# Weight matrices with three neighbouring rows in a partition, and every third column in transposes and left-right products

### What is the reference?

```python
# L0: 12-head attention, scores masked by adj, q/k/v = x @ W + b
# L1: two layers of
u = einsum('bid,bjd->bij', h, h) / sqrt(384); a = softmax(u) * adj; attn = a / (sum(a) + 1e-10)
hl, hs, hr = h @ wl.T + bl, h @ ws.T + bs, h @ wr.T + br
ctx = (attn * upper) @ hl + diag(attn)[..., None] * hs + (attn * lower) @ hr
h = relu(layernorm(ctx) * g + beta)
# L2: 12-head attention with bias 2 * adj, q/k/v = x @ W.T, then out @ Wo.T + bo
# L3: two layers of
m_left, m_right = h @ W_left.T, h @ W_right.T
u = (h @ m_left.T) / sqrt(384) on and above the diagonal, (h @ m_right.T) / sqrt(384) below it
e = exp(u) * adj; ctx = (e / (sum(e) + 1e-10)) @ (h @ W_lin.T + b_lin)
h = relu(layer_norm(ctx) * ln_a + ln_b)
# after each of L0 to L3
x = layernorm(x + result)
```

### What does the change do?

All matrices but the output projection of L2 are laid with rows 3p, 3p+1 and 3p+2 in partition p, in place of rows p, 128+p and 256+p. One run of a load is then 4608 bytes in DRAM in place of three of 1536; the first matrix is still loaded in three pieces of one row for each partition. To match this, transposes of x and h take columns c, c+3, c+6, ... as chunk c, and the left-right products of L3 take their weights' columns i, i+3, i+6, ... as chunk i, so that the result's features lie in the order of h. The number of instructions and what they compute stay the same.

```diff
+def every_third(ap, c):
+
+    return ap.rearrange("p (d c) -> p c d", c=CH)[:, c, :]
...
-        sp.dma_start(place, mats[m].rearrange("(c p) n -> p c n", p=P)).then_inc(loaded, 16)
+        rows = "(c p) n -> p c n" if m == L2_O else "(p c) n -> p c n"
+        sp.dma_start(place, mats[m].rearrange(rows, p=P)).then_inc(loaded, 16)
...
     def load_first(c):
-        sp.dma_start(core.raw[:, 0, c, :], mats[0][c * P:(c + 1) * P, :]).then_inc(core.first_loaded[c], 16)
+        rows = mats[0].rearrange("(p c) n -> p c n", c=CH)
+        sp.dma_start(core.raw[:, 0, c, :], rows[:, c, :]).then_inc(core.first_loaded[c], 16)
...
         for c in range(CH):
-            mm = pe.transpose(ps[:, bank, c * P:(c + 1) * P], core.x[:, 2 * (k % PAIRS) + g, c * P:(c + 1) * P], ident[:, :])
+            mm = pe.transpose(ps[:, bank, c * P:(c + 1) * P], every_third(core.x[:, 2 * (k % PAIRS) + g, :], c), ident[:, :])
...
         for c in range(CH):
-            mm = pe.transpose(ps[:, bank, c * P:(c + 1) * P], src[:, c * P:(c + 1) * P], ident[:, :])
+            mm = pe.transpose(ps[:, bank, c * P:(c + 1) * P], every_third(src, c), ident[:, :])
...
-        cols = slice(i * P, (i + 1) * P)
         for side in range(2):
             wh, wl = weight_of(L3_W[s][side])
             mm = split_matmul(pe, ps[:, bank, side * 2 * P:(side + 1) * 2 * P], [
-                (wh[:, c, cols], wl[:, c, cols], core.hT_high[:, s, c, :], core.hT_low[:, s, c, :])
+                (every_third(wh[:, c, :], i), every_third(wl[:, c, :], i), core.hT_high[:, s, c, :], core.hT_low[:, s, c, :])
                 for c in range(CH)])
```

### What does the profiler show before the change?

The page is one execution under the profiler, slowest core; times in us unless marked ns, Lnnn a source line. Parts: engine busy times, 40 slices in busy tenths (PEclk is TensorE's granted clock), DMA queues, the critical chain, the costliest instruction groups (busy, mean ns, idle before and its releaser), DMA issues. The chain is left out here.

```text
span 407.4 us, 9388 instructions; the slowest of 8 cores (403.3 to 407.4 us)
## 1 busy us (share of the span) xinstructions
PE 388.0 (95%) x3192; PEld 358.7 (88%) x3192; DVE 290.7 (71%) x1069; ACT 232.3 (57%) x721; POOL 201.4 (49%) x303
## 2 busy tenths in 40 slices
PE   7899999999999999999999999999999999999980
PEld 7889998889998899899988899998999999999860
DVE  0564768558678768887999888968764746467786
ACT  1568986785722734231728888858774353444452
POOL 2400250741355644756476673360873462476786
PEclk9899999999999999999999999999999999999996
DMA  5991034002200000401006112112000000000012
GB/s 153 269 241 51 2 90 147 7 1 60 87 30 2 3 0 2 116 2 58 2 2 117 21 42 83 37 59 60 2 2 2 3 10 2 14 2 18 4 55 82
DMA packets 15215, 19.74 MB, mean 48 GB/s; under 512 B 1344, under 2 KB 15168, under 8 KB 15168
## 3 DMA queue, kind: packets, MB, share of 16 engines
q1 hardware_dynamic: 14736, 19.14, 17.0%
q10 hardware_dynamic: 432, 0.00, 0.1%
HBM read 17.57 MB, written 1.57 MB: 47 GB/s over the span
## 5 line engine op out<-in xcount | busy, mean ns | idle before, releaser
L1216 ACT ACTIVATE probs<-scores,neg_max 128x128 f32<-128x128 f32 x192 | 74.4, 393 | 13.0 <-DVE neg_max L1754 12.6
L103 PE MATMUL psum<-high,hT_low 128*128 128x384 f32 x192 | 69.8, 364 | 0.0
L104 PE MATMUL psum<-low,hT_high 128*128 128x384 f32 x192 | 64.9, 338 | 0.0
L105 PE MATMUL psum<-high,hT_high 128*128 128x384 f32 x192 | 64.8, 337 | 0.0
L1754 DVE CUSTOM_DVE_ANT_0 scores<-psum,edge_bias 128x128 f32<-128x128 f32 x192 | 43.0, 285 | 7.5 <-issue 4.3
L103 PE MATMUL psum<-xT_high,low 128*128 128x256 f32 x144 | 42.9, 298 | 2.1 <-DVE low L1698 1.7
L103 PE MATMUL psum<-hT_high,low 128*128 128x256 f32 x144 | 41.8, 290 | 0.6 <-DVE hT_low L1928 0.6
L2764 POOL TENSOR_TENSOR z<-z,gain 128x384 f32<-128x384 f32 x28 | 28.6, 1023 | 26.7 <-DVE z L1922 17.2
L105 PE MATMUL psum<-xT_high,high 128*128 128x256 f32 x144 | 40.9, 284 | 0.0
L1247 ACT ACTIVATE x<-y,y_shift,y_rstd 128x384 f32<-128x384 f32 x30 | 21.1, 705 | 34.8 <-POOL y_shift L2737 34.6
L104 PE MATMUL psum<-xT_low,high 128*128 128x256 f32 x144 | 40.9, 284 | 0.0
(11 more groups left out here) (151 smaller groups left out, 1116.5 us busy)
## 6 DMA issues: line engine op xcount, KB each, us to landing
out_dram<-x SPq DMA_DIRECT2D x8, 192.0 KB, 1.9
x<-in_x_dram SPq DMA_DIRECT2D x1, 1152.0 KB, 14.2
raw<-in_L_gnn_WlT_dram SPq DMA_DIRECT2D x2, 576.0 KB, 8.1
raw<-in_L_gnn_WsT_dram SPq DMA_DIRECT2D x2, 576.0 KB, 6.1
raw<-in_L_gnn_WrT_dram SPq DMA_DIRECT2D x2, 576.0 KB, 5.4
raw<-in_L_gnn_W_leftT_dram SPq DMA_DIRECT2D x2, 576.0 KB, 4.5
raw<-in_L_gnn_W_rightT_dram SPq DMA_DIRECT2D x2, 576.0 KB, 5.2
raw<-in_L_gnn_W_linT_dram SPq DMA_DIRECT2D x2, 576.0 KB, 4.6
```

Of the source, the lines that this page charges most:

```text
L103: pe.matmul(out, sl, mh, start=(i == 0), stop=False)
L104: pe.matmul(out, sh, ml, start=False, stop=False)
L105: last = pe.matmul(out, sh, mh, start=False, stop=(i == n - 1))
L1216: ins = act.activation(core.probs[:, g, pos, :], core.scores[:, g, pos, :], ACT.Exp, scale=-1.0, bias=core.neg_max[:, g, pos:pos + 1], acc ...
```

### What were the times without the change?

| | |
|---|---|
| median of 3 runs | 408.5 us (407.92 to 459.06) |
| the profiled execution's own time | 409.13 us |
| its span, slowest core | 407.4 us (all cores 403.3 to 407.4) |
| TensorE matmul busy | 388.0 us, 95% |
| TensorE weight load busy | 358.7 us, 88% |
| VectorE, ScalarE, GpSimd busy | 290.7, 232.3, 201.4 us |
| DMA | 19.74 MB, 15215 packets, 15168 of them under 2 KB |
| granted TensorE clock, mean | 0.986 to 0.990 of full speed |

### Did it help?

The edit cost 5.7% of the run time.

The changed kernel takes 430.71 us (429.69 to 431.19, 6 runs) against 408.21 us for the kernel before: a ratio of 1.0566, 95% interval 1.0545 to 1.0588. Against 407.3 us, the median of the other four executions of the kernel before, the loss is about 23 us (0.0566 x 407.3). The profiled execution took 429.69 us, and its cores' spans lie between 426.8 and 428.0 us.

The account below looks back on a forecast made before the run. TensorE was taken to bound the kernel, busy for 388.0 of 407.4 us. With -0.3 us from the loads, +0.8 us from the transposes and nothing for the strided left-right loads, it forecast 409 us, range 406 to 427 us.

Parts of the forecast that it names:

- TensorE bounds the kernel: Whole kernel: TensorE is busy for 388.0 of 407.4 us; its two longest waits make 3.0 us together.
- longer DRAM runs bring at most 0.5 us: Loads from DRAM: longer runs speed up only matrices TensorE hardly waits for, so they give back 0 to 0.5 us.
- The slack under the matmul: Left-right products: a load of about 105 ns within the 119 ns repeat with its 256-column matmul leaves some 14 ns.
- The step that failed: Left-right weight loads: reading every third column was expected to fit into the 14 ns slack; called the weak step.
- The term set to 0: The 432 strided weight loads of the left-right products: expected to fit in the slack, adding nothing to the sum.
- The opposite case: Left-right loads: a 12-byte stride reads more slowly and sticks out 432 times; slower by over 2% had chance 0.32.
- a third more: Left-right loads at 140 ns in place of 105: 21 ns out each, 9 us in all, 419 us with the transposes.
- double: Left-right loads doubled to 210 ns: 91 ns x 432 = 39 us added, ending near 448 us.
- the estimated 105 ns: Left-right weight load: 128 contiguous columns at 0.82 ns each take about 105 ns.
- The transposes: 144 transposes of x and h with strided loads: +0.8 us in the sum; 10 ns more on each would be 1.4 us.

### Why was the prediction wrong?

The main cause: 432 weight loads of the left-right products take every third column, so each touches 96 lines of 16 bytes in a partition in place of 32. Each load goes from 188 to 262 ns, no longer fits under its 256-column matmul, and the distance from one to the next rises from 119 to 174 ns on an engine that is 95% busy. The whole change took 430.71 us against 408.21 us before, a ratio of 1.0566. With only the left-right products put back to neighbouring columns the changed kernel took 408.65 us, a ratio of 1.0027; with only their step of three added to the kernel before it took 429.25 us, a ratio of 1.0535. With the columns reordered once, where the matrices are split into high and low parts, and neighbouring columns in every load, it took 409.86 us, a ratio of 1.0044. That the lines count, and not the step as such, was shown by other steps in the same products: 407.92 us at a step of 2 columns (64 lines), 456.79 us at 4 and 460.44 us at 8 (128 lines both).

Point by point:

- That TensorE bounds the kernel held: it was busy for 388.0 of 407.4 us, and the 22.7 us by which the stretch of the left-right products grew came out as about 23 us of time.
- That longer DRAM runs bring at most 0.5 us is not contradicted, but no run had them alone. DMA packets fell from 15215 to 10863, and the changed kernel without the strided left-right loads, which still had the strided transposes, was 1.1 us slower than the kernel before (0.2 to 2.0), not faster. TensorE's wait for the first matrix stayed (1.7 us before, 1.9 after).
- The slack under the matmul, 14 ns by the prediction, was about right. At a step of 2 columns the load gained 8 ns and the distance 2 ns, and the kernel took 407.92 us; at a step of 3 the load gained 74 ns and the distance 55 ns, so 19 ns stayed hidden.
- The step that failed is that the stride was expected to fit into the load's pace, because TensorE takes a moving column in under half the time of a stationary one. By the prediction's own figures the two are 119 / 256 = 0.46 ns and 0.82 ns, which is more than half. More weightily, both are paces of contiguous columns, and neither tells what a load pays for a new line. The load fitted at two columns to a line (step 2, 196 ns) and not at 1.33 (step 3, 262 ns). The term set to 0 was 55 ns x 432 = 23.8 us.
- The opposite case was named as a rival (a strided load reads more slowly and sticks out 432 times), with the right mechanism and count, but at two sizes that both missed: a third more (419 us) and double (448 us). What a load takes rose from the estimated 105 ns to the 174 ns of the new distance, two thirds more. The range ended at 427 us, between the two sizes.
- The transposes were expected to cost 0.8 us, a figure without working: the only size named, 10 ns on each of 144, makes 1.4 us. Their loads grew by 58 ns, from 140 to 198, but their distance only from about 110 to 114 ns, which is an estimated 4 ns x 144 = 0.6 us. That the term came out near is luck, as the load's growth was missed sixfold and most of it stayed hidden. Measured together with the new layout, without the strided left-right loads, they added 1.1 us (0.2 to 2.0); how this divides between transposes and loads was not measured.

The Trainium skill, page "SBUF — State Buffer", in the note on cachelines under "Door 1: The DMA port swizzle", states that SBUF has 16-byte lines, that at least two hits on a line are needed for full bandwidth, and that an access that crosses to a new line pays. This case's runs agree: 196 ns at two fp32 columns to a line, 262 ns at 1.33, 330 ns at one (steps 2, 3 and 4 in the left-right products). The same note sums up the free stride for fp32 as 4; for a weight load the runs here decide otherwise, since steps of 3 and 4 cost 74 and 142 ns.

The page "TensorE: Matmul & The Clock Gate" of the Trainium skill, under "LDWEIGHTS (loading the stationary operand)", gives a load as its columns over 1.2 ns, 107 ns for 128. The trace agrees for the loads of the left-right products with neighbouring columns: (188 - 109) / 96 = 0.82 ns for a column. The transposes' loads do not fit this working: with 128 columns in 140 ns it gives (140 - 109) / 96 = 0.32 ns. So the 105 ns, and the slack from it, compare two kinds of load and are an estimate.

### What carries over to other kernels?

Before a stationary fp32 operand is read at a step, count the 16-byte lines that its 128 columns touch. In the left-right products here, lines x 1.8 ns, compared with the distance of the matmuls that hide the load (119 ns under 256 moving columns), told what it cost: 64 lines were practically free, and 96 or 128 were not. The figure is not a general one: in the transposes of the same kernel 96 lines left a distance of 114 ns. So before a layout is built that needs a step of three or more, measure it in the instruction concerned, or take the step once where the operand is written or split (here 0.9 us more on ScalarE and VectorE together for each of four matrices) and not in every load. In this kernel, whose TensorE is busy for 95% and hardly ever waits for a load, a cut from 15215 to 10863 DMA packets brought no measurable gain.

### What did the runs show of the hardware that was not expected?

A step of 2 in fp32 was practically free for a weight load of the left-right products (196 ns in place of 188, and 2 ns more from load to load), while a step of 3 added 74 ns; from there the price grew by the line and nearly stopped at one line for each column (330 ns at step 4, 339 ns at step 8). In the transposes the same step of 3 lengthened the load by 58 ns and the distance by only 4 ns. ScalarE and VectorE pay for a read at step 3 too: 1163 to 1779 ns for the copy of 1152 columns (53% more) and 1444 to 1732 ns for the subtraction (20% more), against 39% more for the weight load (188 to 262 ns).
